# A two-image attention and state-space kernel: image 0 alone up to the first scan, image 1's padding on GpSimd

## The chip, the cores and the metric

The kernel runs on the 8 cores of one Trainium2 chip. Each core works alone on 2 of the 16 images; no core waits for another. The metric is the device time of the slowest core in microseconds.

## What is computed

Two layers on a 16x16 image with 64 channels. The first is an attention over 2x2 pooled keys, added to the image; the second reads each image in four directions, and per direction it does a norm, a short conv, a step size by softplus, a linear recurrence with 16 states, a gate and a projection. The four results are averaged and normed.

```python
attn = softmax(einsum('bld,bmd->blm', theta, phi)); x = x + sigma * ((attn @ g) @ w_o + b_o)
xs = stack([x, x[:, :, ::-1], x[:, ::-1], x[:, ::-1, ::-1]])          # 4 directions
hs, gate = split(rmsnorm(xs) @ W_in.T, 2)
hs = silu(conv4(hs) + conv_b)
dt_r, Bm, Cm = split(hs @ W_x.T, [R, R + N]); dt = softplus(dt_r @ W_dt.T + b_dt)
state = exp(dt * A) * state + dt * B * u;  y = sum_n(state * C)       # per step, 256 steps
y = (y + hs * Dp) * silu(gate);  h = rmsnorm(x + y @ W_out.T)
out = layernorm(mean over the 4 directions)
```

## The kernel before

All is written out by hand, engine by engine, with semaphores between them. Each engine runs its own list in order, so an instruction that waits holds up all behind it.

The scans of a core are 32 units: 2 images (b) x 2 halves (h, two directions each, 512 columns) x 8 units. k = 2b + h counts the half images and n the units. A unit is two states of 64 of the 128 channels, as a tile of 128 x 1024. Per unit there are five steps. ScalarE makes the decays into a PSUM bank, `decay(n)`, L914, two instructions. The scan's input x_in is the product of du (step times u, spread over the rows by TensorE, `spread_du`, L543) with the replicated rows b_rep: on VectorE (`scan_input`, L1288, reads PSUM), or on GpSimd for the units in `POOL_INPUTS` (L1087, reads a copy of du that ScalarE makes in `du_copy`, L896). VectorE scans (L1299). GpSimd multiplies with c_rep (`product`, L1079). TensorE sums pairs of units into ps_y (`sum_states`, L562), written in iteration n = 3, 5, 7, ... for products up to n - 1.

b_rep and c_rep come through DRAM. ScalarE copies the rows out of PSUM (`b_copy`, `c_copy`) and stores them (`stage_b`, `stage_c`, its own DMA queue). SyncE waits for a store and loads it back, replicated, in eight loads of 512 KB per half image (`load_b`, `load_c`); in the first half image six, since the first four b rows are computed in place (`b_first`). Product n needs c_rep's part of its unit. Each half image but the first gets its conv on TensorE, a sigmoid in three steps on ScalarE (L815 to L821), `conv_times_sigmoid` on VectorE (L1268), and then step size and b, c rows, some units before its first scan.

Ahead of the loop stands the prologue. Both images go together through qkv, scores, softmax (max on VectorE; exp, log, exp and a scale on ScalarE), transposes, output, mean of squares (`mean_square`, L462), rms (`rms_inverse`), product `rms` (L1226) and four padding copies each (`pad`, L1233, L1234). Then image 0 has `conv(0, 0)` (L481) and a SiLU; both gates follow, with a table load of ScalarE on either side; then softplus (`softplus_cap`, `softplus_max`, L1246), `step_times_u`, the spreads, `scan_input(0)` and scan 0. `warm` and `stay_warm` are matmuls on zeros that keep TensorE busy; the latter adds nothing to ps_y.

## Time and profile before

| | us |
|---|---|
| median of 3 runs (range) | 150.73 (150.4 to 151.19) |
| the profiled execution | 150.71 |
| its span on the slowest core | 148.9 |
| spans of the eight cores | 148.1 to 148.9 |
| busy: PE, DVE, ACT, POOL | 128.8, 122.3, 86.7, 96.7 |
| first scan starts | 27.73 |
| last full-size scan parts end | 135.8 |

PE is TensorE, DVE is VectorE, ACT is ScalarE, POOL is GpSimd, and SP is SyncE with the load queue. The timeline of an engine has one row for each instruction or run of like ones: start, length, engine, line, operation, output <- inputs, shape and count. What stands in square brackets is how long the engine stood idle before it and who ended that. A span tells where time goes only together with who waits for whom, so the chain and the waits are read beside it.

### The profile page before, as it was taken

Reading aid. Unit: us, or ns where it says so; the run is one execution under the profiler, and the core shown is the slowest. Engines: PE = TensorE matmul, PEld = TensorE weight load, DVE = VectorE, ACT = ScalarE, POOL = GpSimd, SP = SyncE. Lnnn points to the kernel's source line nnn. Section 1 sums busy time; section 2 is a strip of 40 time slices with the busy share of each in tenths; the row PEclk is TensorE's granted clock in tenths of the full one; section 3 lists DMA queues with packets and bytes.
Section 4 is the critical chain, followed back from the end, with each engine's and each line's share of the span. In section 5 each row is a group of like instructions: output and inputs, shape, how many; then the busy total and the mean of one; then the engine's idle time right before and its main releaser. Section 6 shows DMA issues by size and latency. Waiting matters only on the chain.

```text
span 148.9 us, 1813 instructions; the slowest of 8 cores (148.1 to 148.9 us)
## 1 busy us (share of the span) xinstructions
PE 128.8 (87%) x556; PEld 67.9 (46%) x556; DVE 122.3 (82%) x134; ACT 86.7 (58%) x166; POOL 96.7 (65%) x57
## 2 busy tenths in 40 slices
PE   7987989998889789987989895998879759999972
PEld 7874634364345234433422432443346314555571
DVE  1171678899999789979999999999799999998312
ACT  3168797996686647795357885455545543450121
POOL 8000000000999995799999769999996999999000
PEclk9999999999999999999999999999999999999997
DMA  2730001499992999987899979999400000100000
GB/s 57 148 132 0 0 0 70 113 121 248 264 303 37 207 234 255 268 281 137 205 265 249 327 156 169 266 248 255 132 0 0 0 2 0 22 0 0 0 0 18
DMA packets 6617, 19.32 MB, mean 130 GB/s; under 512 B 1232, under 2 KB 1616, under 8 KB 6608
## 3 DMA queue, kind: packets, MB, share of 16 engines
q1 hardware_dynamic: 5456, 17.12, 48.5%
q10 hardware_dynamic: 1152, 2.10, 4.0%
q8 instruction: 4, 0.07, 0.2%
q14 instruction: 5, 0.04, 0.2%
HBM read 16.99 MB, written 2.23 MB: 129 GB/s over the span
## 4 chain that ended last, share of the span: by engine, by line
PE 27%; POOL 21%; issue 20%; DVE 12%; ACT 9%; DMA 9%; SPq 0%; DVEq 0%; POOLq 0%; ACTq 0%
POOL state L1079 17%; DMA b_rep<-b_stage 6%; DVE state L1299 6%; PE ps_dec L416 5%; PE ps_y L562 4%; DVE x_in L1288 3%; DMA c_stage<-c_rows 3%; PE ps_u L543 3%; POOL x_in L1087 2%; ACT ps_dec L914 2%; PE ps_y L421 2%; POOL whole L1103 2%; PE ps_w L507 1%; PE ps_u L416 1%; ACT L969 1%
## 5 line engine op out<-in xcount | busy, mean ns | idle before, releaser
L1079 POOL TENSOR_TENSOR state<-state,c_rep 128x1024 f32<-128x1024 f32 x30 | 69.9, 2362 | 33.9 <-DVE state L1299 33.9
L1299 DVE TENSOR_TENSOR_SCAN state<-ps_dec,x_in 128x1024 f32<-128x1024 f32 x30 | 67.9, 2276 | 1.5 <-issue 1.4
L914 ACT ACTIVATE ps_dec<-step,a_neg 128x510 f32<-128x510 f32 x60 | 38.6, 678 | 22.0 <-DVE state L1299 21.5
L562 PE MATMUL ps_y<-state,packed 128*64 128x512 f32 x120 | 29.1, 605 | 6.3 <-POOL state L1079 6.3
L1288 DVE TENSOR_TENSOR x_in<-ps_u,b_rep 128x1024 f32<-128x1024 f32 x23 | 27.6, 1202 | 2.5 <-PE ps_u L543 2.5
L543 PE MATMUL ps_u<-whole,packed 128*128 128x512 f32 x40 | 21.6, 623 | 6.4 <-DVE x_in L1288 6.0
L1087 POOL TENSOR_TENSOR x_in<-du,b_rep 128x1024 f32<-128x1024 f32 x7 | 16.5, 2357 | 6.8 <-ACT du L896 6.8
L421 PEld LDWEIGHTS ps_y<-warm_zero 128*128 128x128 f32 x120 | 15.4, 191 | 6.5 <-issue 6.5
L421 PE MATMUL ps_y<-warm_zero 128*128 128x128 f32 x120 | 15.9, 276 | 0.0
L562 PEld LDWEIGHTS ps_y<-state,packed 128*64 128x64 f32 x120 | 7.3, 136 | 17.8 <-issue 8.6
L543 PEld LDWEIGHTS ps_u<-whole,packed 128*128 128x128 f32 x40 | 6.3, 188 | 18.3 <-issue 17.0
L416 PE MATMUL ps_dec<-warm_zero 128*128 128x128 f32 x58 | 10.3, 332 | 1.1 <-DVE warm_zero L1136 1.1
L416 PEld LDWEIGHTS ps_dec<-warm_zero 128*128 128x128 f32 x58 | 9.6, 243 | 2.2 <-DVE warm_zero L1136 1.1
L888 ACT ACTIVATE step<-ps_w 128x512 f32<-128x512 f32 x8 | 4.7, 594 | 7.7 <-PE ps_w L528 7.7
L528 PE MATMUL ps_w<-whole,packed 128*128 128x512 f32 x16 | 8.5, 613 | 0.0
L922 ACT ACTIVATE hsq<-ps_w 128x256 f32<-128x256 f32 x4 | 1.5, 368 | 8.6 <-PE ps_w L602 8.6
L528 PEld LDWEIGHTS ps_w<-whole,packed 128*128 128x128 f32 x16 | 2.7, 189 | 4.9 <-issue 2.5
L1343 DVE TENSOR_TENSOR hnorm<-ps_w,hln 128x256 f32<-128x256 f32 x4 | 1.6, 410 | 3.7 <-ACT hln L933 3.7
L1308 DVE TENSOR_TENSOR_SCAN state<-ps_dec,x_in 128x512 f32<-128x512 f32 x4 | 4.6, 1197 | 0.0
L507 PE MATMUL ps_w<-u_act,packed 128*128 128x512 f32 x8 | 4.2, 605 | 0.0
L1096 POOL TENSOR_TENSOR state<-state,c_rep 128x512 f32<-128x512 f32 x3 | 4.2, 1417 | 0.0
L554 PE MATMUL ps_y<-u_act,diag_d 128*128 128x512 f32 x8 | 4.1, 592 | 0.0
(176 smaller groups left out, 155.3 us busy)
## 6 DMA issues: line engine op xcount, KB each, us to landing
c_rep<-c_stage SPq DMA_DIRECT2D x16, 512.0 KB, 12.2
b_rep<-b_stage SPq DMA_DIRECT2D x14, 512.0 KB, 10.2
b_stage<-b_rows ACTq DMA_DIRECT2D x4, 256.0 KB, 8.1
c_stage<-c_rows ACTq DMA_DIRECT2D x4, 256.0 KB, 4.9
packed<-in_packed SPq DMA_DIRECT2D x1, 906.5 KB, 6.7
packed<-in_packed SPq DMA_DIRECT2D x1, 129.0 KB, 3.4
xa<-in_x_t SPq DMA_DIRECT2D x2, 64.0 KB, 2.7
out<-ofin SPq DMA_DIRECT2D x2, 64.0 KB, 2.3
```

What stands on the lines that cost most here:

```text
L416: mm(bank[:, 0:128], warm_zero[:, :], warm_zero[:, :], start=True, stop=True)
L421: mm(ps_y[:, 0:128], warm_zero[:, :], warm_zero[:, :], start=False, stop=False)
L507: mm(b_bank(b, h)[:, :], w("w_b"), u_act[b][:, half(h)], start=True, stop=True).then_inc(b_mm, 1)
L528: mm((w0 if k == q == 0 else w1)[:, :], select(q), whole[b][:, STEP, half(h)], start=True, stop=True).then_inc(step_spread, 1)
L543: mm(ps_u[:, :], select(u.q), whole[u.b][:, DU, u.cols], start=True, stop=True).then_inc(du_spread, 1)
L562: last = mm(ps_y[ROWS * u.q:ROWS * (u.q + 1), :], w("ident2"), state[(n + i) % H_RING][:, m, :], start=False, stop=(u.j == STEPS - 1 and m ...
L888: f(step2[k % 2][:, q, :], (w0 if k == q == 0 else w1)[:, :], ACT.Copy).then_inc(step2_done, 1)
L914: last = f(into, later(taken), ACT.Exp, scale=a_neg[:, at:at + 1])
L1079: tt(held, held, c_rep[u.k % 2][:, PER * u.j:PER * (u.j + 1), :], ALU.mult).then_inc(products, 1)
L1087: tt(x_in[n % X_RING][:, :, :], du2[u.k % 2][:, :].unsqueeze(1).broadcast_to((128, PER, HALF)), b_rep[u.k % 2][:, PER * u.j:PER * (u.j + 1 ...
L1288: v.tensor_tensor(x_in[n % X_RING][:, :, :], ps_u[:, :].unsqueeze(1).broadcast_to((128, PER, HALF)), b_rep[u.k % 2][:, PER * u.j:PER * (u. ...
L1299: v.tensor_tensor_scan(state[n % H_RING][:, :, :].rearrange("p m t -> p (m t)"), ps_dec[n % 2][:, :], x_in[n % X_RING][:, :, :].rearrange( ...
```

## The change

Up to the first scan, only image 0's work stands on the way. In the attention image 1's steps move behind image 0's on each engine. The softmax's normalization goes from ScalarE (log, exp, two scales) to VectorE (a reciprocal and one product). x2 (the residual) is now made by VectorE, its square for image 1 by GpSimd. The rms product is folded into the padding: `pad` multiplies x2 by the inverse rms, on VectorE for image 0 and on GpSimd for image 1 (four products). The first conv is done a direction at a time, with its SiLU and step projection in halves. Image 1's gate moves into the loop (matmul at n = 16, sigmoid in three steps on ScalarE at n = 17, product on VectorE at n = 18, turned copy at n = 20). The large load of packed weights is split in two. `c_copy(0, 0)` and `stage_c(0)` move behind `decay(0)`, together with image 1's `rms_inverse`. `du_copy(0)` moves from n = 5 to n = 2. The units whose input GpSimd makes are 5, 10, 14, 18, 21, 22, 26, 29 in place of 6, 10, 14, 18, 22, 26, 29. Banks and semaphores follow.

```diff
-POOL_INPUTS = (6, 10, 14, 18, 22, 26, 29)
+POOL_INPUTS = (5, 10, 14, 18, 21, 22, 26, 29)
...
+SECOND = START["b_dt"]
...
-            return (ps_u, w0, ps_y, w0)[m]
+            return (w1, ps_dec[1][:, 0:HALF], w1, w0)[m]
+        def first_spread_bank(q):
+            return (w0, ps_y)[q]
...
-                sp.dma_start(packed[:, FIRST:], a["packed"][:, FIRST:]).then_inc(weights_in, 16)
+                sp.dma_start(packed[:, FIRST:SECOND], a["packed"][:, FIRST:SECOND]).then_inc(conv_weights_in, 16)
+                sp.dma_start(packed[:, SECOND:], a["packed"][:, SECOND:]).then_inc(weights_in, 16)
...
+                mm(attn_bank(b)[:, 2 * C:4 * C], pooled[b][:, :], w("w_o"), start=True, stop=True)
                 for k in range(CHUNKS):
-                    mm(attn_bank(b)[:, POOLED * k:POOLED * (k + 1)], theta[b][:, 128 * k:128 * (k + 1)],
-                       pooled[b][:, 0:POOLED], start=True, stop=True)
-                mm(attn_bank(b)[:, 2 * C:4 * C], pooled[b][:, :], w("w_o"), start=True, stop=True).then_inc(scores_done, 1)
+                    last = mm(attn_bank(b)[:, POOLED * k:POOLED * (k + 1)], theta[b][:, 128 * k:128 * (k + 1)],
+                              pooled[b][:, 0:POOLED], start=True, stop=True)
+                last.then_inc(scores_done, 1)
...
+            def first_conv_direction(d):
+                pe.wait_ge(padded[0], 2 * (d + 1))
+                for pair in range(2):
+                    last = mm(first_conv(d), w_conv[:, pair, :], xpad[0][:, d, 2 * pair:2 * pair + L],
+                              start=(pair == 0), stop=(pair == 1))
+                last.then_inc((conv_first_done, conv_done)[d], 1)
...
-                pe.wait_ge(*((x2_done, IMAGES), (xn_done, 1), (step_w_ready, 1), (step2_done, 1))[m])
+                pe.wait_ge(*((gate_done, 2), (u_done, 1), (c_done, 1), (step2_done, 1))[m])
...
-                if u.s == (7 if u.k == 0 else 3):
+                if u.s == 3:
...
-            qkv(1)
-            warm(2)
             pe.wait_ge(attn_weights_in, 16)
             scores(0)
+            qkv(1)
+            warm(3)
+            attn_turn(0)
             scores(1)
-            warm(4)
-            attn_turn(0)
-            warm(2)
             attn_out(0)
-            attn_turn(1)
             pe.wait_ge(zeroed, ZEROED)
             mean_square(0)
+            step_weights()
+            warm(2)
+            attn_turn(1)
+            warm(2)
+            pe.wait_ge(conv_weights_ready, 1)
+            first_conv_direction(0)
+            gate_proj(0)
+            first_conv_direction(1)
             attn_out(1)
-            step_weights()
-            warm(4)
-            pe.wait_ge(conv_weights_ready, 1)
-            mean_square(1)
-            gate_proj(0)
-            conv(0, 0)
-            gate_proj(1)
             pe.wait_ge(step_w_ready, 1)
-            step_proj(0, 0)
+            for d in range(2):
+                first_step_proj(d)
             b_first(0)
+            b_proj(0, 0)
             b_first(1)
-            b_proj(0, 0)
-            c_proj(0, 0)
             spread_step(0, 0)
             spread_du(0)
+            mean_square(1)
+            c_proj(0, 0)
             spread_step(0, 1)
+            spread_du(1)
             b_first(2)
-            spread_du(1)
             b_first(3)
             conv(0, 1)
-            pe.wait_ge(step2_done, SPLIT)
+            pe.wait_ge(b_first_done, PER + 1)
             warm(9, w1)
             for n in range(UNITS):
                 if n + 2 < UNITS:
...
                     spread_step(3, 0)
+                    gate_proj(1)
                 if n == 17:
...
-                until = RUN * k + (6 if k == 0 else 2)
+                until = RUN * k + (3 if k == 0 else 2)
...
             act.preload_act_table_set(EXP_LN)
             theta_copy(0)
-            theta_copy(1)
             act.wait_ge(attn_weights_in, 16)
             softmax_exp(0)
-            softmax_norm(0)
+            gated_values(0)
+            theta_copy(1)
+            attn_copy(0)
+            act.wait_ge(sigma_b_done, 1)
+            residual(0)
             softmax_exp(1)
-            attn_copy(0)
-            softmax_norm(1)
-            act.wait_ge(sigma_b_done, 1)
             act.wait_ge(zeroed, ZEROED)
-            residual(0)
+            rms_inverse(0)
+            act.preload_act_table_set(SILU)
             attn_copy(1)
-            rms_inverse(0)
-            state_decay()
-            residual(1)
-            rms_inverse(1)
-            act.preload_act_table_set(SILU)
-            conv_silu(0, 0)
+            act.wait_ge(conv_weights_in, 16)
+            first_silu(0)
+            first_silu(1)
             gate_silu(0)
-            gate_silu(1)
             act.preload_act_table_set(EXP_LN)
             softplus_exp(0, 0)
             softplus_log(0, 0)
+            state_decay()
             b_copy(0, 0)
             stage_b(0)
-            c_copy(0, 0)
-            stage_c(0)
             act.wait_ge(weights_ready, 1)
             for n in range(UNITS):
                 decay(n)
+                if n == 0:
+                    rms_inverse(1)
+                    c_copy(0, 0)
+                    stage_c(0)
                 if n == 1:
                     step_copy(0, 0)
+                    step_copy(0, 1)
                     b_first_copy(2)
-                    step_copy(0, 1)
                     b_first_copy(3)
                 if n == 2:
+                    du_copy(0)
                     sigmoid(0, 1, 0)
                     sigmoid(0, 1, 1)
                     sigmoid(0, 1, 2)
...
-                if n == 5 or (n % RUN == 1 and n > 1):
+                if n % RUN == 1 and n > 1:
...
                     step_copy(3, 0)
+                    gate_sigmoid(1)
+                if n == 20:
+                    gate_turned(1)
...
+            def residual_square(b):
+                pool.wait_ge(x2_done, b + 1)
+                tt(x2sq[b][:, :], x2[b][:, :], x2[b][:, :], ALU.mult).then_inc(x2sq_done, 1)
+            def pad(b):
+                pool.wait_ge(rinv1_done, b + 1)
+                for d in range(2):
+                    tt(grid(xpad[b][0:C, d, 3:3 + L]), ordered(x2[b][0:C, :], d), ordered(ln1[b][0:C, :], d), ALU.mult
+                       ).then_inc(padded[b], 1)
+                    pool.wait_ge(padded[b], 2 * d + 1)
+                    tt(grid(xpad[b][C:, d, 2:2 + L]), ordered(x2[b][C:, :], d), ordered(ln1[b][C:, :], d), ALU.mult
+                       ).then_inc(padded[b], 1)
+                    pool.wait_ge(padded[b], 2 * d + 2)
+            residual_square(1)
+            pad(1)
+            scan_input(5)
             for n in range(UNITS - 2):
-                if n + 3 in POOL_INPUTS:
+                if n + 3 in POOL_INPUTS and n not in (2, 15):
                     scan_input(n + 3)
+                if n == 16:
+                    scan_input(18)
                 product(n)
...
+            def softmax_norm(b):
+                dve.wait_ge(esc_done, b + 1)
+                v.reciprocal(erec[b][:, :], esum[b][:, :]).then_inc(erec_done, 1)
+                dve.wait_ge(erec_done, b + 1)
+                v.tensor_tensor(attn[b][:, :, 0:POOLED], attn[b][:, :, 0:POOLED],
+                                erec[b][:, :].unsqueeze(2).broadcast_to((128, CHUNKS, POOLED)), ALU.mult
+                                ).then_inc(attn_done, 1)
+            def gate_product(b):
+                dve.wait_ge(gate_mm, b + 1)
+                dve.wait_ge(gate_sig_done, 1)
+                v.tensor_tensor(gate[b][:, 0, :], gate_bank(b), gate_sig[:, :], ALU.mult).then_inc(gate_done, 1)
...
             constants()
             pooling(0)
+            attn_setup()
+            row_max(0)
             pooling(1)
-            row_max(0)
-            attn_setup()
+            softmax_norm(0)
+            conv_setup()
             row_max(1)
-            conv_setup()
+            residual(0)
+            softmax_norm(1)
+            gated_values(1)
+            pad(0)
             first_b_weights()
-            rms(0)
-            pad(0)
-            rms(1)
             step_weights()
-            pad(1)
             setup()
+            residual(1)
             softplus_cap(0, 0)
             first_b_copy(0)
-            first_b_copy(1)
+            second_b_weights()
             softplus_max(0, 0)
             step_times_u(0, 0)
+            decay_weights()
             zero_first_columns(0)
+            first_b_copy(1)
             zero_first_columns(1)
-            second_b_weights()
             scan_input(0)
...
                     gated(0, 1)
+                    gate_product(1)
```

How the rows move. First TensorE, from the attention output of image 0 to the first step projection. Before (L455 is attention output, L462 mean square, L416 warm, L467 gate, L481 conv, L491 step projection, L426 step weights):

```order
L455 MATMUL ps_w<-xa,gw 128x256
L448 MATMUL ps_u<-packed,attn 128x128 x2
L462 MATMUL ps_w<-x2sq,mean_w 128x256
L455 MATMUL ps_u<-xa,gw 128x256
L426 MATMUL ps_y<-packed 128x128
L416 MATMUL ps_dec<-warm_zero 128x128 x4
L462 MATMUL ps_dec<-x2sq,mean_w 128x256
L467 MATMUL ps_w<-xn,w_gate 128x256
L481 MATMUL ps_dec<-xpad,w_conv 128x512 x2
L467 MATMUL ps_dec<-xn,w_gate 128x256
L491 MATMUL ps_dec<-u_act,w_step 128x512
```

and now (L468 attention output, L475 mean square, L461 transposes of image 1, L488 first conv by direction, L482 gate, L510 step projection):

```order
L468 MATMUL ps_w<-xa,gw 128x256
L475 MATMUL ps_dec<-x2sq,mean_w 128x256
L438 MATMUL ps_y<-packed 128x128
L428 MATMUL ps_dec<-warm_zero 128x128 x2
L461 MATMUL ps_u<-packed,attn 128x128 x2
L428 MATMUL ps_dec<-warm_zero 128x128 x2
L488 MATMUL ps_dec<-xpad,w_conv 128x256 x2
L482 MATMUL ps_w<-xpad,w_gate 128x256
L488 MATMUL ps_dec<-xpad,w_conv 128x256 x2
L468 MATMUL ps_u<-xa,gw 128x256
L510 MATMUL ps_dec<-u_act,w_step 128x256 x2
```

Image 1's mean square and gate have left this stretch, its transposes and output stand between image 0's steps, and conv and step projection are in halves.

ScalarE around the first decays. Before, from the b store on:

```order
L876 DMA b_stage<-b_rows 128x512
L871 ACTIVATE c_rows<-ps_dec 128x512
L881 DMA c_stage<-c_rows 128x512
L914 ACTIVATE ps_dec<-ps_w,a_neg 128x2x255 x4
L888 ACTIVATE step_0<-ps_w 128x512
L853 ACTIVATE b_rep<-ps_y 128x512
L888 ACTIVATE step_0<-ps_w 128x512
L853 ACTIVATE b_rep<-ps_w 128x512
L914 ACTIVATE ps_dec<-step_0,a_neg 128x2x255 x2
L815 ACTIVATE sig<-ps_y,neg_conv_b 128x512
L818 ACTIVATE sig<-sig 128x512
L821 ACTIVATE sig<-sig 128x512
```

and now (L948 decays, L818 and L820 image 1's rms, L905 the c rows, L930 du copy, L835 to L841 the sigmoid):

```order
L910 DMA b_stage<-b_rows 128x512
L948 ACTIVATE ps_dec<-ps_w,a_neg 128x2x255 x2
L818 ACTIVATE ln_1<-ps_y,eps 128x256
L820 ACTIVATE ln_1<-ln_1 128x256
L905 ACTIVATE c_rows<-ps_w 128x512
L915 DMA c_stage<-c_rows 128x512
L948 ACTIVATE ps_dec<-ps_y,a_neg 128x2x255 x2
L922 ACTIVATE step_0<-ps_w 128x512
L922 ACTIVATE step_0<-ps_y 128x512
L887 ACTIVATE b_rep<-ps_w 128x512 x2
L948 ACTIVATE ps_dec<-step_0,a_neg 128x2x255 x2
L930 ACTIVATE du_0<-ps_u 128x512
```

The c rows and their store now stand between decay(0) and decay(1), behind image 1's rms; the du copy stands between decay(2) and the sigmoid of conv(0, 1).

GpSimd from its first product on. Before (L1079 product, L1087 x_in, L1103 step times u):

```order
L1079 ISA
L1079 TENSOR_TENSOR state<-state,c_rep 128x1024 x3
L1087 TENSOR_TENSOR x_in<-du_0,b_rep 128x1024
L1079 TENSOR_TENSOR state<-state,c_rep 128x1024
L1103 TENSOR_TENSOR whole<-whole,u_act 128x512
L1079 TENSOR_TENSOR state<-state,c_rep 128x1024 x3
L1087 TENSOR_TENSOR x_in<-du_1,b_rep 128x1024
```

and now (L1155 square and L1161, L1164 padding of image 1, L1125 x_in, L1117 product, L1141 step times u):

```order
L1155 ISA
L1155 TENSOR_TENSOR x2sq<-x_1 128x256
L1161 TENSOR_TENSOR xpad<-x_1,ln_1 64x256
L1164 TENSOR_TENSOR xpad<-x_1,ln_1 64x256
L1161 TENSOR_TENSOR xpad<-x_1,ln_1 64x256
L1164 TENSOR_TENSOR xpad<-x_1,ln_1 64x256
L1125 TENSOR_TENSOR x_in<-du_0,b_rep 128x1024
L1117 TENSOR_TENSOR state<-state,c_rep 128x1024 x4
L1141 TENSOR_TENSOR whole<-whole,u_act 128x512
L1117 TENSOR_TENSOR state<-state,c_rep 128x1024 x3
L1125 TENSOR_TENSOR x_in<-du_1,b_rep 128x1024
```

Its x_in for unit 5 stands ahead of product 0, where the one for unit 6 stood between products 2 and 3.

## Rows read from the trace of the kernel before

**Rows 1.** Stretches of the slowest core, columns as in the first line; the loop.

```profile
core 0: us, PE busy (x) PEld busy (x) DVE busy (x) ACT busy (x) POOL busy (x), PEclk, DMA share, GB/s
...
27.70:135.80 108.10, 94.96 (x390) 44.35 (x388) 104.63 (x72) 66.84 (x115) 91.48 (x42) 1.00 0.66 162
```

**Rows 2.** Timeline of VectorE (start us, us, instruction), up to the first scan.

```profile
15.34 0.42 DVE L1226 TENSOR_TENSOR xn<-x,ps_w 128x256 f32<-128x256 f32 x1 [3.73 <-ACT ps_w L800]
15.86 0.29 DVE L1233 COPY xpad<-xn 64x256 f32<-64x256 f32 x1
...
23.64 0.75 DVE L1246 SCALAR_TENSOR_TENSOR whole<-ps_dec,packed,soft 128x512 f32<-128x512 f32 x1
...
26.47 1.22 DVE L1288 TENSOR_TENSOR x_in<-ps_u,b_rep 128x1024 f32<-128x1024 f32 x1 [0.56 <-PE ps_u L543]
27.73 2.29 DVE L1299 TENSOR_TENSOR_SCAN state<-ps_dec,x_in 128x1024 f32<-128x1024 f32 x1
```

**Rows 3.** Timeline of ScalarE, up to the first scan.

```profile
10.24 0.52 ACT L780 ACTIVATE attn<-ps_w,erec 128x64 f32<-128x64 f32 x2
...
12.72 0.47 ACT L792 ACTIVATE x2sq<-ps_w,sigma_b 128x256 f32<-128x256 f32 x1
...
17.93 1.28 ACT L969 ACT_TABLE_LOAD   x1
...
25.41 0.33 ACTq L881 DMA_DIRECT2D c_stage<-c_rows  x1
```

**Rows 4.** Timeline of TensorE, up to the first scan.

```profile
7.68 0.56 PE L439 MATMUL ps_w<-pooled,theta 128*128 128x64 f32 x4
...
13.71 0.67 PE L462 MATMUL ps_w<-x2sq,mean_w 128*128 128x256 f32 x2 [0.48 <-ACT x L793]
...
17.25 1.90 PE L481 MATMUL ps_dec<-xpad,w_conv 128*128 128x512 f32 x4
```

**Rows 5.** Timeline of VectorE, in the loop.

```profile
34.49 0.74 DVE L1268 SCALAR_TENSOR_TENSOR u_act<-ps_y,packed,sig 128x512 f32<-128x512 f32 x1
35.15 2.28 DVE L1299 TENSOR_TENSOR_SCAN state<-ps_dec,x_in 128x1024 f32<-128x1024 f32 x1
...
49.39 2.29 DVE L1299 TENSOR_TENSOR_SCAN state<-ps_dec,x_in 128x1024 f32<-128x1024 f32 x1 [0.32 <-issue]
52.77 1.22 DVE L1288 TENSOR_TENSOR x_in<-ps_u,b_rep 128x1024 f32<-128x1024 f32 x1 [1.09 <-PE ps_u L543]
...
107.67 1.22 DVE L1288 TENSOR_TENSOR x_in<-ps_u,b_rep 128x1024 f32<-128x1024 f32 x1 [0.84 <-PE ps_u L543]
```

**Rows 6.** Timeline of ScalarE, in the loop.

```profile
32.07 0.69 ACT L815 ACTIVATE sig<-ps_y,neg_conv_b 128x512 f32<-128x512 f32 x1
...
46.10 0.69 ACT L815 ACTIVATE sig<-ps_w,neg_conv_b 128x512 f32<-128x512 f32 x1 [1.17 <-PE ps_w L481]
```

**Rows 7.** Timeline of TensorE, in the loop.

```profile
44.08 1.98 PE L481 MATMUL ps_w<-xpad,w_conv 128*128 128x512 f32 x4
...
104.64 1.94 PE L562 MATMUL ps_y<-state,packed 128*64 128x512 f32 x8 [0.89 <-POOL state L1079]
```

**Rows 8.** Timeline of GpSimd.

```profile
37.48 7.01 POOL L1079 TENSOR_TENSOR state<-state,c_rep 128x1024 f32<-128x1024 f32 x3 [33.95 <-DVE state L1299]
45.01 2.35 POOL L1087 TENSOR_TENSOR x_in<-du,b_rep 128x1024 f32<-128x1024 f32 x1 [0.52 <-ACT du L896]
...
87.11 2.36 POOL L1087 TENSOR_TENSOR x_in<-du,b_rep 128x1024 f32<-128x1024 f32 x1 [2.31 <-ACT du L896]
```

**Rows 9.** DMA issues from 25.0 to 28.5 us, median us to landing.

```profile
c_rep<-c_stage SPq DMA_DIRECT2D x1, 512.0 KB, 9.3
c_stage<-c_rows ACTq DMA_DIRECT2D x1, 256.0 KB, 2.6
```

**Rows 10.** The same, from 68.0 to 68.6 us (third half image).

```profile
c_rep<-c_stage SPq DMA_DIRECT2D x1, 512.0 KB, 6.8
```

**Rows 11.** Chain that ended last (start us, us, what).

```profile
41.56 4.29 DMA c_stage<-c_rows
```

128 lines of the change are left out of this document (74 added, 54 removed).

## The prediction

> **What bounds the kernel now.** I read the cores first (all eight within 148.1 to 148.9 us, clocks 0.992 to 1.000, so one core stands for all), then the table of stretches, then the engines' timelines. The profiled execution took 150.71 us with a span of 148.9; the median of the runs is 150.73, so a shift of the span is a shift of the forecast. The program has three stages. Up to 27.73 us a chain of small steps runs from the input to the first scan. From 27.7 to 135.8 VectorE is busy 104.63 of 108.10 us [rows 1]: this is the scan loop, VectorE is its bound, and the reader is to see that GpSimd is not far behind with 91.48 us. After 135.8 comes a tail that the change leaves as it is.
>
> Within the loop VectorE stands still five times: 0.32 us before scan 6, 1.09 before x_in 8, 0.92 before scan 10, 0.21 before scan 14, 0.84 before x_in 24; the first, second and fifth are in [rows 5]. Who ends them tells who follows close: scan 6 waits for its decay, which ScalarE makes after the sigmoid of image 1's first conv [rows 6], which waits for TensorE's conv at 44.08, which stands behind the sum of products 0 and 1 [rows 7], and those wait for GpSimd. GpSimd starts product 0 at 37.48 [rows 8], though scan 0 ended at 30.0: it waits for the first c_rep load, issued 28.03 and landed 9.3 us later, 37.3 [rows 9]. So there are two heads of the loop, the first scan and the first c load, and the change moves them by different amounts.
>
> **The prologue.** I follow image 0's chain. scores(0) no longer stands behind qkv(1) and two warm matmuls: 6.55 in place of 7.68 [rows 4], row maximum and exponentials keep their lengths and end at 8.4. VectorE then finishes pooling(1) (8.2 to 8.6), takes the reciprocal and one product in place of ScalarE's log, exp and two copies: attention ends at 9.2 (before 10.76, [rows 3]). The transposes start at 9.3; the copy back to xa no longer waits for image 1's exponentials, attn_out starts at 10.3, the square at 11.1 (before 12.72, [rows 3]). mean_square no longer waits for x2: 11.7 (13.71, [rows 4]), 2.0 earlier. Log and exp end at 13.3. Then padding: before, one product of 0.42 (L1226) and four copies of 0.29 [rows 2]; now four products that read two SBUF tiles, of which only two stand before the first conv half. The trace has no such product of this shape; bounds are the copy's 0.29 and the product's 0.42, I take 0.42 (same operation, same columns), pitch 0.35. First conv half at 14.2 in place of the whole conv at 17.25 [rows 4]: 3.05. The SILU table load (1.28, [rows 3]) and the copy for image 1 fit between 13.3 and the end of that half, 15.1. Conv halves and gate are six 128x256 passes of 0.43, the last ends 16.4; SiLU of the second half 0.4 instead of 0.69 for the whole: u at 16.85 (19.92). attn_out(1) lies under that SiLU. Step projection half: step sum ready 17.75 against 21.19. ScalarE runs one gate instead of two (0.67 less) and then the second table load, so the softplus exp starts at 18.8 (22.32) and softplus_max at 20.15 in place of 23.64 [rows 2]: 3.5 earlier. From there the chain is as before: spread 20.95, x_in 0 at 23.0 (26.47), **first scan at 24.2 in place of 27.73** [rows 2]. The added first_b_copy(1) and a_neg (0.69 and 0.17) end at 22.5 and fit under the 2.1 us of the two spreads; without that cover they would cost 0.9. All other edits before the scan (split of the packed load, moved weight copies, residual on VectorE) have 0.3 us or more of room and I cost them at nothing. With 0.29 for the pads the scan comes 0.15 earlier; I allow 0.5 either way for the sum.
>
> **What is given back at scan 2.** After scan(1) VectorE runs x_in 2, then conv_times_sigmoid(0,1) (L1268), then scan 2. Before, this product started at 34.49 [rows 5]; its sigmoid had started at 32.07 [rows 6] and was done at 34.08. Now x_in 2 ends at 31.1, but ScalarE's order is decay(2), du_copy(0), three sigmoid steps; du_copy(0) waits for x_in 2. So it runs 31.15 to 31.7 (0.57), the sigmoid 31.7 to 33.7 (2.0 as before), the product starts at 33.8 and scan 2 at 34.45. VectorE waits 2.7 us, and of 3.5 us **0.7 are left** (35.15 before). This is the largest giving back. Of the three waits in the code ahead of it none is shorter: decay(2) would be done at 30.3.
>
> **The c load.** c_copy(0,0) and its store move behind decay(0) and rms_inverse(1). decay(0) ends 23.4; mean_square(1) stands behind spread_du(0) on TensorE, ends 23.5; log and exp to 24.4, copy, store issued at 25.05, only 0.35 before today's 25.41 [rows 3]. It lands 2.6 later by [rows 9] where nothing but a b store was ahead; now the b_rep load (issued 23.3) is under way. The other bound is the 4.29 of the chain row [rows 11], where six loads were. I take 3.0, nearer to the first since one load is under way, so load_c(0,0) is issued at 28.1. Its own time: 9.3 with the b load 1.1 us ahead [rows 9], 6.8 with it 2.8 us ahead in the third round [rows 10]. Here it is 4.8 ahead, but the first round is slower; I take 7.8, and 6.8 and 9.3 for the range. c_rep lands at 35.9, between 34.5 and 38.7.
>
> By the Trainium skill (DMA: Bandwidth & Descriptors, Queues, rings and completion order) each DMA engine alternates packet by packet between the queues that have work, so the store would get half of the engines beside a load: up to twice its 2.6, 5.2, with c_rep at 38.1 and a time of 150.4, inside rival (a). The 4.29 of the chain row, on the same pair of queues, shows less than twice, and I keep the 3.0.
>
> **GpSimd.** Image 1's square and padding (five products, between 17.4 and some 30) have no row; the product of 1024 columns takes 2.35 [rows 8] and theirs have 256, so each lies under that, and conv(1,0) needs them only at 42.6. x_in 5 runs at 31.7 to 34.05, before c_rep lands, so it is free. x_in 6 returns to VectorE and its 2.35 [rows 8] and 0.52 us of waiting leave GpSimd's row of products. Product 0 at 36.0, product 1 done 40.7. TensorE reaches the first sum at 40.8 (x_in 4 ends 38.9, spread 0.95, warm 0.86), so conv(1,0) starts at 42.65 (44.08), sigmoid 44.6, decay(6) done 47.9. VectorE: scans 2 to 5 as before with 0.7, x_in 7 ends 48.25, scan 6 at 48.3 against 49.39: 1.1. Product 3 ends 45.4, step_times_u(0,1) 46.7, so the spread for x_in 8 no longer waits for GpSimd, and x_in 8 starts right behind scan 6 at 50.5 against 52.77 [rows 5]: **2.25 earlier**. Its b_rep load is issued at some 43.5 and lands by 50.3 with the 6.8 of [rows 10].
>
> From here the loop keeps its pattern. VectorE has one x_in less (21; 1.12) and one gate product more (0.35), 0.77 net. GpSimd: before, it waited 2.31 for the du copy in front of x_in 18 [rows 8]; now product 15 fills that gap, and x_in 21 (2.35) comes on top: product 19 ends at 102.5 against 104.6. That is what counts, since TensorE has the sum behind product 19 (L562 at 104.64, [rows 7]) ahead of the spread for x_in 24, at 107.67 [rows 5]. VectorE would be ready at 103.8, the spread gives x_in 24 at 105.55. So the 0.77 turns into waiting, and the loop and the tail are 2.1 earlier. ScalarE's gate steps (three of 0.45 and a turn of 0.35) fall in its free time (busy 66.84 of 108.10, [rows 1]), TensorE's gate matmul ahead of sums that wait for GpSimd; without that cover they would cost 1.7.
>
> Sum: 3.5 (first scan) - 2.8 (wait for the sigmoid) + 0.4 (scan 6) + 1.15 (x_in 8) - 0.15 (GpSimd ahead of x_in 24) = 2.1. 150.71 - 2.1 = **148.6 us**.
>
> **The rivals.** (a) The c load lands late, at 37.3 to 38.8: with x_in 8 at c_rep's landing + 14.2 (two products 4.7, sum 1.9, conv 1.9, sigmoid 2.1, decay 1.3, scan 2.2), the 2.25 falls to 1.3 or below nothing, 149.6 to 151.0, mostly the same. For it: the first round's loads are the slowest of the four. Against: it starts farther behind b_rep than any c load of the trace. (b) Slower: the same mechanism past its point. Zero gain is at a landing of 38.55; past 39.3 the kernel is slower by over 0.75. With a store of 4.3 and a load like the fourth of the first round (12.5 us) it lands at 41.9, x_in 8 starts at 56.1 and the time is 154. (c) The change doesn't bring the first scan forward as said: another wait in the new order of the prologue (step weights, first conv half, mean_square(1) on a bank) eats 1.5 of the 3.5; scan 2 goes to 35.9 and the time is near 150.1 (2.1 less 1.5 is 0.6). (d) Better: GpSimd is not what holds x_in 24, because it gains at x_in 10 what it lost, or the sigmoid's wait is shorter; the 0.77 counts and the time is 147.5.
>
> **How the numbers follow.** Forecast (147.9 to 149.5) 0.57; (a) 0.16; (b) 0.09; (c) 0.06; (d) 0.12. The runs of this kernel tell 0.5% (0.75 us) from no change, not less. Faster by more: the forecast, (d) and a third of (a), 0.74; within: 0.17; slower: (b), 0.09. The range leaves out (b) and the far end of (d): 147.3 to 150.7. Its high end is a c landing at 38.5, its low end is (d) with the prologue's 0.5.
>
> **What would show each step.** First scan near 24.2; a wait of 2 to 3 us on VectorE before conv_times_sigmoid(0,1) ended by ScalarE; scan 2 at 34.0 to 34.9; c_rep's landing or product 0 at 36.0; x_in 5 on GpSimd before product 0; scan 6 at 48.3; no wait of VectorE before x_in 8; a wait of some 1.7 us before x_in 24 ended by TensorE. A first product after 38.6 would break the forecast, and so would a first scan after 25.5.

## The result and the profile after

| | before | after |
|---|---|---|
| median of 4 runs (range), us | 150.91 (150.4 to 151.19) | 152.75 (151.78 to 153.02) |
| ratio to before, 95% interval | | 1.0118 [1.0093, 1.0143] |
| profiled execution, its span | 150.71, 148.9 | 153.02, 151.2 |
| spans of the eight cores | 148.1 to 148.9 | 147.0 to 151.2 |
| predicted | | 148.6 (147.3 to 150.7) |

Here and below the ratios leave out executions over 1.5% above the fastest of the same kernel (four of e9's seven, so that nothing is concluded from e9's time), while medians and ranges leave out only one of e3's ten, of 253.46 us, in which four cores had a mean clock of 0.56.

The kernel is slower, and the prediction said faster. The first thing to see is the list of cores of the kernel after:

```profile
core 0: 151.2 us, clock 0.975
...
core 2: 151.1 us, clock 0.971
core 3: 147.0 us, clock 0.980
```

Before, all cores lay within 0.8 us; now 4.2 us lie between them, and the metric is the slowest. Every clock is lower too (before 0.992 to 1.000). Core 3 comes nearest to what was predicted, core 0 is far from it, so both are shown. VectorE of core 0, timeline (start us, us, instruction, idle before it):

```profile
24.63 2.29 DVE L1384 TENSOR_TENSOR_SCAN state<-ps_dec,x_in 128x1024 f32<-128x1024 f32 x1
...
34.05 0.75 DVE L1353 SCALAR_TENSOR_TENSOR u_act<-ps_y,packed,sig 128x512 f32<-128x512 f32 x1 [2.57 <-ACT sig L841]
34.71 2.28 DVE L1384 TENSOR_TENSOR_SCAN state<-ps_dec,x_in 128x1024 f32<-128x1024 f32 x1
...
49.51 2.29 DVE L1384 TENSOR_TENSOR_SCAN state<-ps_dec,x_in 128x1024 f32<-128x1024 f32 x1 [0.86 <-DVE x_in L1373]
52.80 1.22 DVE L1373 TENSOR_TENSOR x_in<-ps_u,b_rep 128x1024 f32<-128x1024 f32 x1 [1.01 <-DMA b_rep<-b_stage]
...
104.95 1.23 DVE L1373 TENSOR_TENSOR x_in<-ps_u,b_rep 128x1024 f32<-128x1024 f32 x1 [2.06 <-PE ps_u L570]
...
109.98 1.23 DVE L1373 TENSOR_TENSOR x_in<-ps_u,b_rep 128x1024 f32<-128x1024 f32 x1 [1.60 <-PE ps_u L570]
```

These answer to [rows 2, 5]. The first scan came at 24.63 in place of 27.73, the wait for the sigmoid is 2.57, scan 2 stands at 34.71 against 35.15. Up to here the prediction holds. ("x_in 8" is the product that unit 8's scan reads.) Then x_in 8 starts at 52.80, no earlier than before (52.77), and now a DMA ends the wait; and x_in 23 and x_in 24 wait 2.06 and 1.60 us for TensorE, where before only x_in 24 waited, 0.84. Core 3 has x_in 8 at 50.02 without a wait:

```profile
50.02 1.23 DVE L1373 TENSOR_TENSOR x_in<-ps_u,b_rep 128x1024 f32<-128x1024 f32 x1
```

**The loads.** GpSimd of core 0 waits 3.00 us for the c load before product 0, at 37.60 (against [rows 8], 37.48):

```profile
32.24 2.36 POOL L1125 TENSOR_TENSOR x_in<-du,b_rep 128x1024 f32<-128x1024 f32 x1 [4.27 <-ACT du L930]
37.60 4.67 POOL L1117 TENSOR_TENSOR state<-state,c_rep 128x1024 f32<-128x1024 f32 x2 [3.00 <-DMA c_rep<-c_stage]
```

Its c store, issued at 25.29, took 5.3 us beside the b load; before it took 2.6 on every core [rows 9], now 3.2 to 5.3 (4.9 on core 3). DMA issue, us to landing:

```profile
c_stage<-c_rows ACTq DMA_DIRECT2D x1, 256.0 KB, 5.3
```

SyncE waits for that store, so the first c load and the four loads behind it are issued from 30.63 on. They are still moving when the second half image's b store is issued at 36.64: it takes 9.2 us, and the b load that x_in 8 needs is issued only at 45.87 and takes 6.9:

```profile
30.63 0.53 SPq L398 DMA_DIRECT2D c_rep<-c_stage  x1
31.20 0.60 SPq L390 DMA_DIRECT2D b_rep<-b_stage  x1
31.85 2.36 SPq L398 DMA_DIRECT2D c_rep<-c_stage  x3
45.87 0.51 SPq L390 DMA_DIRECT2D b_rep<-b_stage  x1
```

```profile
b_stage<-b_rows ACTq DMA_DIRECT2D x1, 256.0 KB, 9.2
```

```profile
b_rep<-b_stage SPq DMA_DIRECT2D x1, 512.0 KB, 6.9
```

45.87 + 6.9 = 52.8. VectorE of core 0 was ready at 51.8. On core 3 the same load is issued at 44.21 and takes 5.4: 49.6, in time for 50.02. Over the eight cores this load lands between 48.0 and 52.8, too late on cores 0, 2 and 5. In the kernel before the same landings lie between 48.4 and 52.6, and cost next to nothing: x_in 8 started at 51.9 to 52.8 anyway, on seven cores behind a wait for TensorE, on one behind the load.

**The clock.** TensorE of core 0, around hid_mean(0, 0) (L640):

```profile
92.77 0.65 PE L621 MATMUL ps_w<-yg,packed 128*64 128x256 f32 x4
96.64 1.22 PE L640 MATMUL ps_w<-hsq,mean_w 128*128 128x256 f32 x2 [3.21 <-ACT hsq L956]
97.65 1.92 PE L581 MATMUL ps_y<-u_act,diag_d 128*128 128x512 f32 x2
99.36 1.91 PE L433 MATMUL ps_y<-warm_zero 128*128 128x128 f32 x8
101.20 2.66 PE L589 MATMUL ps_y<-state,packed 128*64 128x512 f32 x8
```

and its stretches (us, PE busy, PEld, DVE, ACT, POOL, then the granted clock as a share of 2.4 GHz, DMA share, GB/s):

```profile
85.00:95.90 10.90, 8.43 (x36) 3.60 (x32) 10.90 (x10) 7.97 (x16) 10.90 (x6) 1.00 0.90 201
95.90:102.70 6.80, 6.06 (x16) 3.66 (x18) 6.77 (x4) 4.09 (x8) 6.80 (x4) 0.50 1.03 275
```

For 6.8 us TensorE was granted half its clock, 1.2 GHz, right after it had stood idle for 3.21 us. All eight cores have this idle stretch and a stretch at half clock after it, 3.4 us long on six of them and 6.8 on cores 0 and 6. The summation takes 2.66 where it takes 1.94 [rows 7]. Core 2 has a second low stretch, from 53.6: its x_in 8 waits 1.68 us for the load, TensorE then stands idle for 2.35 us, and from x_in 8 to x_in 24 that core takes 57.6 us, where the cores with one low stretch of 3.4 us take 55.7 to 55.9. So a late load can cost twice, once as the wait and once through the clock. The idle stretch comes from ScalarE:

```profile
93.85 1.30 ACT L948 ACTIVATE ps_dec<-step,a_neg 128x510 f32<-128x510 f32 x2 [1.84 <-DVE state L1384]
95.89 0.42 ACT L861 ACTIVATE gate<-gate 128x256 f32<-128x256 f32 x1 [0.75 <-DVE gate L1319]
96.22 0.37 ACT L956 ACTIVATE hsq<-ps_w 128x256 f32<-128x256 f32 x1
```

The squares (L956) stand behind the turned gate (L861), which waits for the gate product, the last of VectorE's three steps behind scan 18. And unit 21's spread, which before lay ahead of hid_mean on TensorE, is gone with its input on GpSimd.

### The profile page after: what moved, and what is told of

Same layout as the page of the kernel before. It is cut to its first block, busy times and chain, and to the rows that moved or that the text cites. A ratio compares the mean times of both kernels' runs of the same rounds, so it can differ in the third digit from the quotient of the medians.

```text
span 151.2 us, 1802 instructions; the slowest of 8 cores (147.0 to 151.2 us)
## 1 busy us (share of the span) xinstructions
PE 128.9 (85%) x550; PEld 69.2 (46%) x550; DVE 122.3 (81%) x135; ACT 85.1 (56%) x157; POOL 102.6 (68%) x63
## 4 chain that ended last, share of the span: by engine, by line
PE 32%; DVE 17%; issue 17%; ACT 13%; DMA 9%; POOL 9%; SPq 0%; DVEq 0%; ACTq 0%; POOLq 0%
DVE state L1384 9%; PE ps_y L589 7%; POOL state L1117 6%; DMA b_rep<-b_stage 5%; ACT ps_dec L948 4%; DMA c_stage<-c_rows 4%; PE ps_dec L428 4%; PE ps_y L433 4%; PE ps_u L570 3%; DVE x_in L1373 3%; PE ps_y L581 2%; PE ps_w L640 1%; POOL x_in L1125 1%; PE ps_dec L488 1%; PE ps_u L428 1%
## 5 line engine op out<-in xcount | busy, mean ns | idle before, releaser
L1117 POOL TENSOR_TENSOR state<-state,c_rep 128x1024 f32<-128x1024 f32 x30 | 70.0, 2362 | 3.4 <-DMA c_rep<-c_stage 3.4
L948 ACT ACTIVATE ps_dec<-step,a_neg 128x510 f32<-128x510 f32 x60 | 38.6, 678 | 19.5 <-DVE state L1384 19.0
L1373 DVE TENSOR_TENSOR x_in<-ps_u,b_rep 128x1024 f32<-128x1024 f32 x22 | 26.5, 1207 | 5.2 <-PE ps_u L570 4.1
L1125 POOL TENSOR_TENSOR x_in<-du,b_rep 128x1024 f32<-128x1024 f32 x8 | 18.9, 2357 | 12.9 <-ACT du L930 12.9
L570 PE MATMUL ps_u<-whole,packed 128*128 128x512 f32 x38 | 20.4, 620 | 7.0 <-DVE x_in L1373 6.7
L433 PEld LDWEIGHTS ps_y<-warm_zero 128*128 128x128 f32 x120 | 16.3, 201 | 7.1 <-issue 7.0
L1155 POOL TENSOR_TENSOR x2sq<-x 128x256 f32<-128x256 f32 x1 | 0.6, 613 | 14.3 <-DVE x L1302 14.3
L428 PE MATMUL ps_dec<-warm_zero 128*128 128x128 f32 x48 | 9.0, 343 | 1.1 <-DVE warm_zero L1193 1.1
L428 PEld LDWEIGHTS ps_dec<-warm_zero 128*128 128x128 f32 x48 | 8.3, 249 | 2.0 <-DVE warm_zero L1193 1.1
L555 PE MATMUL ps_w<-whole,packed 128*128 128x512 f32 x14 | 7.5, 614 | 0.5 <-DVE whole L1331 0.5
L956 ACT ACTIVATE hsq<-ps_w 128x256 f32<-128x256 f32 x4 | 1.5, 375 | 10.4 <-PE ps_w L629 8.6
L1161 POOL TENSOR_TENSOR xpad<-x,ln 64x256 f32<-64x256 f32 x2 | 1.5, 730 | 6.4 <-ACT ln L820 6.3
L640 PE MATMUL ps_w<-hsq,mean_w 128*128 128x256 f32 x8 | 3.0, 463 | 3.2 <-ACT hsq L956 3.2
L581 PE MATMUL ps_y<-u_act,diag_d 128*128 128x512 f32 x8 | 5.0, 710 | 0.0
```

The lines of the kernel that those rows point to most:

```text
L428: mm(bank[:, 0:128], warm_zero[:, :], warm_zero[:, :], start=True, stop=True)
L433: mm(ps_y[:, 0:128], warm_zero[:, :], warm_zero[:, :], start=False, stop=False)
L555: mm((first_spread_bank(q) if k == 0 else w1)[:, :], select(q), whole[b][:, STEP, half(h)], start=True, stop=True).then_inc(step_spread, 1)
L570: mm(ps_u[:, :], select(u.q), whole[u.b][:, DU, u.cols], start=True, stop=True).then_inc(du_spread, 1)
L581: mm(ps_y[:, :], diag_d[:, :], u_act[b][:, half(h)], start=True, stop=False)
L640: mm(w0[:, L * h:L * (h + 1)], mean_w[:, :], hsq[:, :], start=True, stop=True).then_inc(hms_done, 1)
```

## The experiments

My theory after the comparison: two causes, (1) the late loads, which begin with the c store and reach the slowest core, and (2) TensorE's idle stretch and the low clock behind it. The rivals: the units given to GpSimd cost the time by themselves; the clock only follows; the early wait for the sigmoid is what counts. One table for all, since a slowest core hides what the others do. "Median core" is the median over the spans of all cores in all executions of a kernel, "slowest" the median of the slowest spans; eight spans for each execution.

| kernel | us, median (range) | ratio, 95% interval | median core | slowest |
|---|---|---|---|---|
| before | 150.7 to 150.8, by comparison | 1 | 148.4 | 148.9 |
| after | 152.75 (151.78 to 153.02) | 1.0118 [1.0093, 1.0143] | 148.2 | 151.0 |
| e1 warm | 151.66 (149.97 to 152.8) | 1.0039 [1.0003, 1.0074] | 147.1 | 149.9 |
| e9 gate ahead | 152.11 (149.61 to 152.59) | 0.9954 [0.9931, 0.9977] | 147.1 | 150.3 |
| e7 before, idle | 154.91 (154.27 to 156.45) | 1.029 [1.0248, 1.0333] | 151.9 | 153.1 |
| e10 c early | 150.08 (149.62 to 150.11) | 0.9952 [0.9935, 0.9969] | 147.6 | 148.3 |
| e3 c early, first | 150.14 (149.88 to 150.41) | 0.9959 [0.9942, 0.9977] | 147.7 | 148.3 |
| e2 inputs as before | 150.23 (149.79 to 152.4) | 0.996 [0.9928, 0.9991] | 147.3 | 148.4 |
| e6 unit 21 back | 151.04 (149.89 to 152.97) | 1.0009 [0.9989, 1.003] | 147.2 | 149.2 |
| e5 warm, c early | 149.7 (148.79 to 149.91) | 0.9917 [0.9894, 0.994] | 146.6 | 147.3 |
| e8 inputs, c early | 148.67 (148.46 to 148.78) | 0.9864 [0.9848, 0.988] | 146.6 | 146.9 |
| e4 sigmoid late | 152.32 (151.34 to 153.24) | 1.0101 [1.0042, 1.016] | 148.6 | 150.5 |
| e11 e8, sigmoid late | 148.5 (147.83 to 149.19) | 0.9852 [0.9822, 0.9882] | 145.5 | 146.7 |
| e12 e8, du copy late | 148.73 (147.9 to 149.16) | 0.9857 [0.9828, 0.9885] | 145.0 | 146.9 |

### The clock: e1, e9, e7

e1 fills TensorE's idle stretch in the changed kernel:

```diff
                 if n == 18:
+                    pe.wait_ge(step2_done, SPLIT * 2 * IMAGES)
+                    warm(9, w1[:, L:])
                     hid_start(0, 0)
```

> The changed kernel with nine warm matmuls on zeros (half a bank of w1, 0.28 us each) on TensorE ahead of image 0's first hidden projection at n = 18, where TensorE then stands idle for 3.21 us on every core before the mean of squares. Nothing else waits for less. Theory 1 (the idle stretch takes the clock down to 1.2 GHz at about 93 to 98 us, and the slow sum, conv and spread behind it make x_in 23 and 24 late): no core shows a granted clock of 0.5 near 95 us, the wait before x_in 24 falls from 1.6 to about 0.8 us, the wait before x_in 23 (0.6 to 2.1) goes; time 150.5 to 151.5 against 152.75. Rival (the idle stretch costs by its waiting alone, or the loss is all in late DMA): time within 0.4 of 152.75.

151.66; no half clock near 95 us on any core, and x_in 23 waits on none. hid_mean starts no earlier than in the changed kernel (93.71 on core 4 of e1 with x_in 8 at 49.88, 93.84 on core 3 of after with x_in 8 at 50.02), so TensorE is as late there as it was, only not idle: at this lateness it is the clock that held x_in 23. The wait before x_in 24, forecast to fall to 0.8, stayed at 1.51 to 1.56, since the sum behind product 19 now holds it, and that waits for GpSimd. The median core gained 1.1 us (148.2 to 147.1). The slowest did not gain all of it: on core 1 of the profiled run the loads held x_in 8 for 2.35 us, on VectorE:

```profile
53.32 1.22 DVE L1375 TENSOR_TENSOR x_in<-ps_u,b_rep 128x1024 f32<-128x1024 f32 x1 [2.35 <-DMA b_rep<-b_stage]
```

e9 shortens the idle stretch by order alone:

```diff
-                if n == 20:
-                    gate_turned(1)
                 if n == 18:
                     step_copy(3, 1)
-                if n == 20:
+                if n == 19:
+                    gate_turned(1)
                     hid_squares(0, 0)
...
                 if n == 18:
                     gated(0, 1)
+                if n == 17:
+                    gate_product(1)
```

> The changed kernel with image 1's gate product on VectorE behind scan 17 instead of behind scan 18, and on ScalarE the gate turned and the squares of hid (0, 0) ahead of decay(20): same work, same GpSimd inputs, no warm matmuls. Theory (TensorE stood idle for 3.2 us since hid_mean(0, 0) waited for squares that stood behind the gate's steps): that idle stretch goes below 1 us on all cores, no half clock between 85 and 110 us, x_in 23 without a wait, 151.2 to 152.0, as with the warm matmuls. Rival (the gate's place matters nothing; what took the clock down is the missing spread of unit 21): TensorE idle 2 us or more and a low stretch on some cores all the same, 152.3 to 152.9.

The squares were indeed what hid_mean waited for: 0.48 us of idle are left before it. But 1.40 came up before the next matmul, which waits for yg (a tile of the gate steps). TensorE of core 7 and of core 0:

```profile
91.43 0.70 PE L640 MATMUL ps_w<-hsq,mean_w 128*128 128x256 f32 x2 [0.48 <-ACT hsq L956]
93.52 1.10 PE L581 MATMUL ps_y<-u_act,diag_d 128*128 128x512 f32 x2 [1.40 <-DVE yg L1412]
94.46 1.05 PE L433 MATMUL ps_y<-warm_zero 128*128 128x128 f32 x8
```

```profile
94.95 1.55 PE L581 MATMUL ps_y<-u_act,diag_d 128*128 128x512 f32 x2 [1.40 <-DVE yg L1412]
96.29 1.92 PE L433 MATMUL ps_y<-warm_zero 128*128 128x128 f32 x8
```

With the same two idle stretches core 7 kept its clock and core 0 lost it for 3.4 us; three of eight cores lost it here (0, 2, 4), and two near 54 (1, 5), behind a late load. x_in 23 waited on none of the eight, and from x_in 8 to x_in 24 cores 0, 2 and 4 took 54.9 us like those that kept the clock, so the drop near 95 cost nothing that reaches VectorE: TensorE comes there earlier (diag_d 43.2 us after x_in 8 on core 0, against 44.9 in the changed kernel) and has the time to spare. The one near 54 did: cores 1 and 5 took 56.4 and 56.6. The expectation of idle below 1 us and of no low stretch missed, the one for x_in 23 held.

e7 puts idle time into the kernel before, and nothing else:

```diff
                 if n == 19:
+                    pe.wait_ge(inputs, 22 - on_pool(22))
                     hid_mean(0, 0)
```

> The kernel before, in which TensorE waits before hid_mean(0, 0) until x_in 21 is made, about 3.2 us in which it has nothing to do; no other work is added. Theory (an idle stretch of that length is enough for the clock): a stretch of 3.4 us or more at 1.2 GHz after it on all cores, the spread and the sum behind it 0.5 to 0.9 us longer each, x_in 23 0.6 to 2.1 us late; 151.4 to 152.6. Rival (the clock falls only together with the other things that the change did in the prologue, or the drop costs nothing): no low stretch, and a delay of x_in 23 of at most 0.6 us, or none; 150.8 to 151.3.

154.91, more than any theory said (152.6). It allows the cleanest comparison, as the idle stretch is 2.72 us on every core, and the clock fell on four of them (1, 2, 5, 7). TensorE of core 3, which kept it, and of core 5, which had 6.8 us at half clock:

```profile
98.09 0.70 PE L612 MATMUL ps_w<-hsq,mean_w 128*128 128x256 f32 x2 [2.72 <-DVE x_in L1289]
98.63 1.02 PE L554 MATMUL ps_y<-u_act,diag_d 128*128 128x512 f32 x2
...
100.47 1.94 PE L562 MATMUL ps_y<-state,packed 128*64 128x512 f32 x8
```

```profile
97.81 1.22 PE L612 MATMUL ps_w<-hsq,mean_w 128*128 128x256 f32 x2 [2.72 <-DVE x_in L1289]
98.82 1.91 PE L554 MATMUL ps_y<-u_act,diag_d 128*128 128x512 f32 x2
...
102.37 2.72 PE L562 MATMUL ps_y<-state,packed 128*64 128x512 f32 x8
```

And x_in 23 and x_in 24 on the two:

```profile
103.50 1.22 DVE L1289 TENSOR_TENSOR x_in<-ps_u,b_rep 128x1024 f32<-128x1024 f32 x1 [0.76 <-PE ps_u L543]
...
108.53 1.22 DVE L1289 TENSOR_TENSOR x_in<-ps_u,b_rep 128x1024 f32<-128x1024 f32 x1 [1.61 <-PE ps_u L543]
```

```profile
106.19 1.23 DVE L1289 TENSOR_TENSOR x_in<-ps_u,b_rep 128x1024 f32<-128x1024 f32 x1 [3.55 <-PE ps_u L543]
...
111.22 1.23 DVE L1289 TENSOR_TENSOR x_in<-ps_u,b_rep 128x1024 f32<-128x1024 f32 x1 [1.60 <-PE ps_u L543]
```

The idle time alone costs 0.76 us at x_in 23; 6.8 us at half clock cost 2.8 more, 3.4 us cost 1.3 to 1.7 more (waits of 2.06 to 2.43 on cores 1, 2, 7). x_in 24 then adds its own wait, 1.6 against 0.84 before. From x_in 8 to x_in 24 the kernel before takes 54.9 us on all cores; e7 takes 56.5 on the four that kept the clock, 58.0 to 58.2 on cores 1, 2 and 7, and 59.5 on core 5. So the idle stretch costs 1.6 us by its waiting alone, and the clock 1.5 to 1.7 or 2.9 on top, which is how the time could exceed what I had forecast: I had counted only what reaches x_in 23. In the same way, in e10 cores 0 and 3 had 6.8 us and waited 1.92 and 2.09 at x_in 23, the six others 0.54 to 0.83.

### The loads: e3, e10

```diff
             b_copy(0, 0)
             stage_b(0)
+            c_copy(0, 0)
+            stage_c(0)
             act.wait_ge(weights_ready, 1)
```

(on TensorE c_proj(0, 0) moves ahead of spread_step(0, 0), and the two lines behind decay(0) go)

> The changed kernel with the copy and the store of the first c rows back ahead of decay(0), and its projection ahead of the first spread on TensorE. The store is issued about 2.6 us earlier (22.6 in place of 25.3), beside nothing but the b store, so it should take about 2.6 us and not 4.4 to 5.3; the first scan comes 0.4 to 0.9 later (one 512-column projection ahead of the spread). Theory 2 (late DMA of the first round is a main part of the loss on the slowest core): product 0 starts at 31.5 to 34 on all cores, the spread between the cores at x_in 8 shrinks, time 151.0 to 151.8. Rival (the clock alone): no better than 152.5.

> The changed kernel with the first C rows copied and stored before decay(0) alone, once more, for its trace. Theory: 150.0 to 150.4; the C store is issued near 22.0 and takes 2.1 to 2.6 us, product 0 starts by 35, x_in 8 without a wait on all cores, all eight cores within 1.5 us of each other, and the idle stretch of 3.2 us before hid_mean(0, 0) with its low clock still there on all of them, with x_in 23 waiting 0.6 us or more. Rival (the early store only moves the lateness on): some core still waits over 1 us for a B load at x_in 8.

The second is the first once more, for its trace, since the first has none at its usual time. 150.14 and 150.08: 2.6 and 2.7 us less than after, and 0.4 to 0.5% faster than before. The first expectation was 0.9 us too careful in the time (151.0 at the least) and had product 0 at 31.5 to 34, where it starts at 33.6 to 34.6. The second held but for two small points: the store takes 2.0 us where 2.1 was the least, and x_in 23 waits 0.54 on core 1 where 0.6 was. The c store is issued at 21.4 to 22.3, ahead of the b load, and takes 2.0 to 2.2 on all cores; the second b store takes 2.9 to 7.8. On core 0 its load is issued at 43.42 and takes 5.0. GpSimd and VectorE:

```profile
34.02 4.67 POOL L1117 TENSOR_TENSOR state<-state,c_rep 128x1024 f32<-128x1024 f32 x2 [0.19 <-DMA c_rep<-c_stage]
```

```profile
49.98 1.21 DVE L1373 TENSOR_TENSOR x_in<-ps_u,b_rep 128x1024 f32<-128x1024 f32 x1
```

x_in 8 waits on none of the eight cores, and their spans go from 147.0-151.2 to 146.9-148.3. The median core gained only 0.6 us, the slowest 2.7: the store set the spread. The idle stretch of 3.21 us and the half clock are still there on all cores.

### GpSimd's inputs: e2, e6

```diff
-POOL_INPUTS = (5, 10, 14, 18, 21, 22, 26, 29)
+POOL_INPUTS = (6, 10, 14, 18, 22, 26, 29)
```

with the inputs where they were; e6 takes only 21 out of the list.

> The changed kernel with GpSimd's inputs as in the kernel before (6, 10, 14, 18, 22, 26, 29, at their old places). Theory 1: x_in 6 stands between products 2 and 3 again, so x_in 8 waits for GpSimd at about 52.5 on every core, as before, and the differences between the cores from DMA landings are covered; TensorE gets its spread for unit 21 back, which cuts the idle stretch of 3.2 us by one matmul pair (0.9) and puts a wait for GpSimd (1.8) ahead of it, so the clock may stay up. Time 150.3 to 151.5. Rival (the new input list is what gains, the prologue is what loses): 153 or more.

> The changed kernel with unit 21's x_in back on VectorE and unit 5's still on GpSimd. Theory (the idle stretch of TensorE before hid_mean(0, 0) takes the clock to 1.2 GHz, and it arises since unit 21's spread has gone from TensorE and the sum behind product 15 no longer waits): no stretch at half clock between 85 and 110 us, x_in 23 without a wait, 150.9 to 151.8, as with the warm matmuls alone. Rival (giving unit 5 to GpSimd costs the time, since VectorE then comes to x_in 8 before the loads have landed, and unit 21 is neutral): 152.3 to 152.9.

e2 150.23: TensorE again waits 1.5 us for GpSimd near 90, no half clock in the loop. The expectation had x_in 8 at 52.5 on every core, held by GpSimd; it starts at 49.9 to 50.1 without a wait on cores 0, 2, 5 and 7, and at 51.1 to 52.0 right behind its load (51.0 to 51.9) on the four others. So the cover of the kernel before did not come back in e2, and its gain is at least in part the clock that it keeps: the median cores of e1 and e2 are at 147.1 and 147.3. What more e2 has on its slowest core (148.4 against 149.9) these runs do not separate.

e6 151.04: x_in 23 waits on no core, though the half clock came on five: cores 0, 4, 6 and 7 near 95, after an idle stretch of 1.65 us, and core 2 near 54, after one of 2.04. So e6's forecast of the time held and that of the clock did not. The low clock still had its price, at x_in 24. Cores 0 and 1:

```profile
107.38 1.23 DVE L1373 TENSOR_TENSOR x_in<-ps_u,b_rep 128x1024 f32<-128x1024 f32 x1 [1.55 <-PE ps_u L570]
```

```profile
104.21 1.19 DVE L1373 TENSOR_TENSOR x_in<-ps_u,b_rep 128x1024 f32<-128x1024 f32 x1
```

x_in 8 was at 51.45 on core 0 and at 49.95 on core 1. From there to x_in 24 the five cores with a low stretch take 55.9 us, cores 1, 3 and 5, which kept the clock, 54.3. That is 0.6 less than the 54.9 of e2, e5 and e8 and of the kernel before: with unit 21 on VectorE and the clock kept, x_in 24 does not wait. The time of e6 is 0.8 above e2's; e6 lost the clock and has unit 5 in place of unit 6 on GpSimd, and the runs do not separate the two.

### Both causes: e5, e8

> The changed kernel with both causes removed: eight warm matmuls and a wait for the spread of the step ahead of hid_start(0, 0), so that TensorE does not stand idle before hid_mean(0, 0), and the first C rows copied and stored before decay(0), a load earlier. Theory (two causes, the low clock near 95 us and the late C and B loads that reach the slowest core at product 0 and x_in 8): the gains add up. The first alone gave 151.66 and the second alone 150.14, from 152.75, so at most 1.1 + 2.6 less: 148.6 to 149.4, no low clock between 85 and 110 us on any core, product 0 without a wait for the C load on most cores, and the first waits of VectorE after scan 2 at x_in 8 under 0.5 us. Rival (one cause: the C store alone, the clock being a consequence of a late core): 150.1, as with the second alone.

> The changed kernel with GpSimd's inputs as before (units 6, 10, 14, 18, 22, 26, 29) and the first C rows stored before decay(0). Theory (the inputs' part was worth minus 2.5 us on the slowest core mostly by cover: x_in 8 waits for the du of unit 6 on GpSimd anyway, so that early loads bring little there): 149.6 to 150.2, little under the 150.23 of the first part alone. Rival (the two gains add up, 2.5 + 2.6): 147.7 to 148.5.

e5 is e1 and e10 together, e8 is e2 and e10. e5 came to 149.7, 0.3 above its range; its slowest core is at 147.3 and its median core at 146.6. Three of its six executions have 2.3 to 2.6 us outside that span, and three of e1's ten 2.1 to 2.7, where the others have about 1.8; these are the two kernels with the warm matmuls, and why stays open. (The expectation says eight of them; both kernels have nine.) In e5 VectorE of core 0 has x_in 8 at 50.48 and x_in 24 at

```profile
105.37 1.22 DVE L1375 TENSOR_TENSOR x_in<-ps_u,b_rep 128x1024 f32<-128x1024 f32 x1 [1.53 <-PE ps_u L570]
```

and TensorE the sum behind product 19 at

```profile
102.34 1.94 PE L589 MATMUL ps_y<-state,packed 128*64 128x512 f32 x8 [0.59 <-POOL state L1119]
```

e8 gives 148.67, 1.4% faster than before, with all eight cores within 0.7 us in the profiled execution. It was forecast at 149.6 to 150.2, by cover, or 147.7 to 148.5 if the gains added up. It lies between the two: by adding, 152.75 - 2.5 - 2.7 = 147.6 was due, and 4.1 of those 5.2 us came. x_in 24 starts at 105.35 in e8 and at 105.37 in e5: with the clock kept, e8's list of inputs and e5's come out the same there, VectorE waiting 1.53 in e5 and 0.50 in e8. e6's list did better where the clock was kept (54.3 from x_in 8 on, against 54.9); with the early c store and a kept clock it was not run.

### The wait for the sigmoid: e4, e11, e12

e4 puts conv_times_sigmoid(0, 1) behind scan 2 in the changed kernel, e11 does it in e8:

```diff
-                if n == 1:
+                if n == 2:
                     conv_times_sigmoid(0, 1)
-                if n == 2:
                     scan_input(3)
```

and e12 puts the du copy of e8 behind the sigmoid:

```diff
                 if n == 2:
-                    du_copy(0)
                     sigmoid(0, 1, 0)
                     sigmoid(0, 1, 1)
                     sigmoid(0, 1, 2)
+                    du_copy(0)
```

> The changed kernel with conv_times_sigmoid(0,1) behind scan 2 instead of ahead of it. The 2.57 us that VectorE waits for the sigmoid go, since scan 2 fills them (31.5 to 33.7) and the product starts at 34.1 as now; scan 2 is 3.2 us earlier. Theory 1 with 2: x_in 8 stays where it is, since the b rows of the second half image leave at the same time and their load lands at 51 to 52.8, so the gain is at most 0.5 us: 152.2 to 152.8. Rival (the wait for the sigmoid is what costs the change its gain): 150.2.

> The version with GpSimd's inputs as before and C early (148.67), and conv_times_sigmoid(0, 1) behind scan 2 instead of ahead of it. Theory (with loads on time, the 2.57 us that VectorE waits for the sigmoid is gained but for the 1.2 us by which decay(4) becomes late behind softplus_abs): 146.8 to 147.8. Rival (the loads bind again at x_in 8 as soon as VectorE is earlier): 148.2 to 148.9 with a DMA wait of over 1 us at x_in 8 on the slowest core.

> The same version (148.67) with du_copy(0) behind the three sigmoid steps on ScalarE instead of ahead of them; unit 5 is not on GpSimd, so nothing needs the copy early. Theory: the wait of 2.57 us at conv_times_sigmoid(0, 1) gets shorter by what the copy takes on ScalarE and what it waited for x_in 2's spread, 0.6 to 1.6 us, and all of it reaches the end: 147.1 to 148.1. Rival (the loads or product 0 bind instead): 148.4 to 148.9.

In e4 scan 2 starts 3.2 us earlier counted from scan 0, as forecast, and the time is 152.32, 0.4 us below after: decay(4) comes 1.18 late and x_in 8 waits up to 2.03 for the loads. In e11 and e12 the median core gains 1.1 and 1.6 us on e8 and the slowest 0.2 and none. In e12 the rival's reason shows: x_in 8 starts right behind its load on cores 0, 2, 4 and 6, the latest on core 2 at 51.09 with the load down at 51.0 and an idle of 1.87 us, while on core 7, with the load down at 47.2, it starts at 48.38 without a wait. In e11 the time was the rival's, but its sign, a DMA wait of over 1 us on the slowest core, did not come: the waits for the load are 0.46 and 0.29, and core 4 waits 1.00 for TensorE's spread. The gain in the typical core was the theory's. The fastest kernels are e11, e12 and e8, whose intervals overlap: 1.4 to 1.5% faster than before.

## Why the prediction failed

Its prologue held. First scan 24.2 (23.5 to 24.7 by core, 24.63 on core 0), wait for the sigmoid 2 to 3 us (2.57, by ScalarE), scan 2 34.45 (34.71), x_in 5 on GpSimd at 31.7 (32.24): 3.1 gained, most given back, as said.

**The step that failed first** is "I take 3.0" for the c store beside one load. It took 3.2 to 5.3 us, 5.3 on the slowest core. The chain row of 4.29 [rows 11], which I read as a bound from above, was none: of the six loads issued beside that store only the last were still moving, and the same trace had a 256 KB store of 7.9 us on core 0, the b store of the second half image. By the Trainium skill (DMA: Bandwidth & Descriptors, Queues, rings and completion order) each DMA engine takes turns, packet by packet, between the queues that have work; the estimate that the prediction made from it, up to 5.2, agrees with the slowest core's 5.3, though the cores spread from 3.2 to 5.3 in after and one took 6.0 in e9. The same estimate does not reach the 9.2 us of the second b store, over three times what a store alone takes, and no run here shows why.

**The second** is "Its b_rep load is issued at some 43.5 and lands by 50.3". It left out the b store of the second half image, which runs beside the late loads of the first and ahead of that load, and took 9.2 us (7.9 before); the load was issued at 45.87 and landed at 52.8. In the trace before it was issued at 45.21, later than the 43.5 that I gave it; the store itself was issued only 0.7 us earlier in after (36.64 against 37.34) and took 1.3 longer. Rival (a) had the cause (late c load) but followed it through products and the conv alone: with c_rep at 37.4 it gives x_in 8 at 51.6, and VectorE of core 0 was indeed ready at 51.8. So of the 2.3 us by which core 0 missed the forecast 50.5, 1.3 came by rival (a)'s way and 1.0 by the load; on core 2, ready at 50.5, all 1.7 came by the load.

Two smaller slips did not decide it. The c load's own time was 6.8 and not 7.8, which by luck hid 1.0 of the store's lateness, so that c_rep landed at 37.4 and not later. And "six 128x256 passes" of the prologue are five in the order that the prediction itself sets out; its 16.4 goes with five.

**The third** is that one core stood for all. Before, the wait for TensorE's spread ahead of x_in 8 covered landings up to 52.6; the change took that cover away, so that each core shows its own loads, and the slowest of eight counts. e10 prices the loads: 2.7 us of the time, with what a late x_in 8 costs through the clock near 54 in it.

**The fourth** is "ScalarE's gate steps fall in its free time". They did, but the squares behind them had a reader: TensorE stood idle for 3.21 us before hid_mean and then ran at half clock, which held x_in 23 for 0.6 us and more, on cores 0 and 6 for 2.1. I named what would be lost without cover as ScalarE's own time (1.7) and did not ask who waits behind it. The order of TensorE around L612, with unit 21's spread gone, was there to be read. e1 prices the clock: 1.1 us.

**x_in 24** was right in mechanism: product 19 at 102.5 and x_in 24 at 105.55 in the forecast, 102.34 and 105.37 in e5, where both disturbances are gone; and as forecast, the 0.77 saved on VectorE turned into waiting. e6's cores 1, 3 and 5 bear it out from the other side: with unit 21 on VectorE and the clock kept x_in 24 does not wait, so it is unit 21 on GpSimd that holds it elsewhere. In the changed kernel itself TensorE's lateness hid it (109.98). With both causes taken out, e5's slowest span is 147.3 (147.0 profiled) against a forecast of 148.9 - 2.1 = 146.8; its time, 149.7, is 1.1 above the forecast 148.6, as part of its executions have the longer rest outside the span. Core 3's 147.0 in the changed kernel is near the forecast partly by luck: it has the half clock too, and an earlier scan 2 (33.91) and x_in 8 (50.02). The sign was wrong since the two causes were left out of the sum.

## What to carry to other kernels

Where a wait that all cores share is removed, read what it hid on each core, above all transfers, since the slowest of eight landings becomes the time; and follow a late store through every store and load queued after it, not only to its first reader. When work moves to an engine's "free time", list the instructions behind it and their readers, and check what the reader's engine then does: a matmul engine that stands idle can be paid for twice, once in waiting (1.6 us in e7) and once in clock (1.5 to 2.9 more, on the cores where it fell). A gain of the typical core that the slowest does not show is a gain still to be had.

## What was not expected of the hardware

- An idle stretch of TensorE of the same length takes the clock on some cores and not on others: with 3.21 us on 8 of 8 (after, e10), with 2.72 on 4 of 8 (e7), with 1.65 on 4 of 8 (e6), with 0.48 and 1.40 on 3 of 8 (e9), with about 1.5 on none near there (e2, e8), and with 1.79 on none in the kernel before. Near 54, behind a late load, 2.35 (after), 2.04 (e6), 2.83 and 1.95 (e9) took it, while 1.61 (after), 1.80 and 1.73 (e9) did not. The length of one idle stretch does not settle it, and what else does stays open.
- A low stretch in the loop is 3.4 or 6.8 us long, and the longer cost VectorE 1.1 to 1.6 us more at x_in 23 (after, e7, e10).
- The same 256 KB store takes 2.0 to 2.2 us close behind another store (e10), 3.2 to 5.3 beside one load of 512 KB (after; 6.0 on a core of e9), and up to 9.2 with five such loads issued ahead of it (after; up to 10.3 in e1).
